# The second layer of a four-layer graph network: mask and maximum in one instruction per head, and a new order of the work around it

### Which function is being tuned?

```python
q = (x @ Wq + bq).reshape(b, n, H, HD)
k = (x @ Wk + bk).reshape(b, n, H, HD)
v = (x @ Wv + bv).reshape(b, n, H, HD)
scores = jnp.einsum('bqhd,bkhd->bhqk', q, k) / jnp.sqrt(jnp.float32(HD))
scores = scores + (1.0 - adj)[None, None, :, :] * -1000000000.0
attn = jax.nn.softmax(scores, axis=-1)
out = jnp.einsum('bhqk,bkhd->bqhd', attn, v).reshape(b, n, d)
return out @ Wo + bo
...
h = jnp.maximum(_layernorm(x, axis=-1), 0.0)
x = x + _L1_gnn_ref(h, adj, ...)
```

### Which lines change?

- Mask and maximum (`mask_scores`, `max_scores`) become one `tensor_tensor_reduce` per graph and head, 128x128 each, that reads the scores from PSUM, writes the masked scores to SBUF and the row maximum to `mx`: 32 per group in place of four masks and four maxima.
- TensorE makes the queries of f = 1 first and those of f = 0 last; ScalarE copies them in this order, and `q_done` is counted so.
- The output projection of a half is cut into its two graphs, which are put in different places.
- The first turn of probabilities of a group moves to the end of the group before, and the two copies of it on ScalarE as well; it waits for the copy of the values there.
- On ScalarE, the normalisation for the group after moves ahead of an exponential, the first exponential ahead of the copy of the turned activations, and the last exponential of a group into the next group.
- VectorE's sums and GpSimd's scaling are put in another order to match.

The diff; places where only the first and the last group are adapted are left out:

```diff
@@ -341,11 +341,14 @@
                     pe.wait_ge(S("masked"), 4 * g)
                 pe.wait_ge(hi_ready, g + G + 1)
                 pe.wait_ge(lo_ready, g + G + 1)
+                project_f(0, 1, q1_hi, q1_lo, "q_done")
                 if isinstance(g, int) and g == 0:
+                    project_f(0, 0, q1_hi, q1_lo, "q_done")
                     pe.wait_ge(S("fin0"), G)
                 for f in range(C):
                     project_f(2, f, k1_hi, k1_lo, "k_done")
-                    project_f(0, f, q1_hi, q1_lo, "q_done")
+                if not (isinstance(g, int) and g == 0):
+                    project_f(0, 0, q1_hi, q1_lo, "q_done")
             def scores(g, half):
@@ -388,14 +391,14 @@
                                           pr_t[:, C * b2 + f, r, :], start=True, stop=True)
                 m.then_inc(S("pv_done"), 1)
-            def project_o(p):
+            def project_o(p, b2, last):
                 pe.wait_ge(S("o_lo_ready"), p + 1)
                 if not (isinstance(p, int) and p == 0):
                     pe.wait_ge(S("fin1"), p)
-                for b2 in range(PB):
-                    m = proj_n(half_bank(7, b2), (o_hi, o_lo), nodes(b2), o1_hi, o1_lo)
-                m.then_inc(S("y_done"), 1)
+                m = proj_n(half_bank(7, b2), (o_hi, o_lo), nodes(b2), o1_hi, o1_lo)
+                if last:
+                    m.then_inc(S("y_done"), 1)
             def v1(g):
@@ -412,21 +415,24 @@
             def l1(g, first_o):
                 project_qk(g)
-                pe.wait_ge(S("v1_ready"), g)
-                turn_p(0, 2 * g - 2, 0)
+                turn_p(0, 2 * g - 2, 1)
                 scores(g, 0)
-                turn_p(0, 2 * g - 2, 1)
                 if first_o:
-                    project_o(2 * g - 3)
+                    project_o(2 * g - 3, 1, False)
                 apply_p(0, 2 * g - 2)
                 pe.wait_ge(S("pt_ready"), 8 * g - 4)
                 turn_p(1, 2 * g - 1, 0)
+                if first_o:
+                    project_o(2 * g - 3, 0, True)
                 turn_next(g)
                 turn_p(1, 2 * g - 1, 1)
+                project_o(2 * g - 2, 1, False)
                 scores(g, 1)
                 v1(g)
-                project_o(2 * g - 2)
                 apply_p(1, 2 * g - 1)
+                project_o(2 * g - 2, 0, True)
+                pe.wait_ge(S("v1_ready"), g + 1)
+                turn_p(0, 2 * g, 0)
             pe.wait_ge(su_lo, 1)
             project_qk(0)
@@ -434,6 +440,8 @@
             turn_next(0)
             scores(0, 1)
             v1(0)
+            pe.wait_ge(S("v1_ready"), 1)
+            turn_p(0, 0, 0)
             l1(1, False)
             with pe.Fori(2, G) as g:
                 l1(g, True)
...
@@ -673,19 +683,16 @@
             def mask_scores(g, half, b2):
                 p = 2 * g + half
-                dve.wait_ge(S("s_done"), p + 1)
                 if not (isinstance(g, int) and p < 1):
                     dve.wait_ge(S("shifted"), 2 * p + b2 - 1)
-                dve.tensor_tensor(sc[:, b2], ps[:, 0:R, b2 * C * N:(b2 + 1) * C * N].rearrange(
-                    "p r (f n) -> p r f n", f=C),
-                    maskb[:].unsqueeze(1).unsqueeze(1).broadcast_to([P, R, C, N]), ALU.add)\
-                   .then_inc(S("masked"), 1)
-
-            def max_scores(g, half, b2):
-
-                dve.wait_ge(S("masked"), 4 * g + 2 * half + b2 + 1)
-                dve.tensor_reduce(mx[:, b2, :], sc[:, b2].rearrange("p r f n -> p (r f) n"), AX_X,
-                                  ALU.max).then_inc(S("max_ready"), 1)
+                dve.wait_ge(S("s_done"), p + 1)
+                dve.nop(nofuse=True)
+                for r in range(R):
+                    for f in range(C):
+                        o = b2 * C * N + f * N
+                        i = dve.tensor_tensor_reduce(sc[:, b2, r, f, :], ps[:, r, o:o + N], maskb[:], 1.0, LEAST, ALU.add,
+                                                     ALU.max, mx[:, b2, r * C + f:r * C + f + 1])
+                i.then_inc(S("masked"), 1)
             def lo_1(n):
                 dve.wait_ge(hi_ready, n + 1)
@@ -718,28 +725,24 @@
                 stats(g + G + 2, *stats_args)
                 mask_scores(g, 0, 0)
                 mask_scores(g, 0, 1)
-                max_scores(g, 0, 0)
-                max_scores(g, 0, 1)
+                if has_y:
+                    add1(g - 2, 1, 2 * g - 3)
                 if has_o:
                     o_lo_part(2 * g - 2)
-                if has_y:
-                    add1(g - 2, 1, 2 * g - 3)
+                sum_probs(2 * g, 0, 0)
+                invert_sums(2 * g, 0, 0)
                 mask_scores(g, 1, 0)
-                max_scores(g, 1, 0)
                 mask_scores(g, 1, 1)
                 lo_1(g + G + 1)
-                max_scores(g, 1, 1)
-                sum_probs(2 * g, 0, 0)
-                invert_sums(2 * g, 0, 0)
                 sum_probs(2 * g, 0, 1)
-                if has_o:
-                    add1(g - 1, 0, 2 * g - 2)
                 invert_sums(2 * g, 0, 1)
                 sum_probs(2 * g + 1, 1, 0)
-                sum_probs(2 * g + 1, 1, 1)
                 if has_o:
                     o_lo_part(2 * g - 1)
                 invert_sums(2 * g + 1, 1, 0)
+                if has_o:
+                    add1(g - 1, 0, 2 * g - 2)
+                sum_probs(2 * g + 1, 1, 1)
                 invert_sums(2 * g + 1, 1, 1)
             l1(0, (2, S("fin0"), G), False, False)
@@ -947,38 +950,43 @@
                 act.activation(flat(vals[:, 0]), flat(ps[:, 4:6, :]), ACT.Copy).then_inc(S("v1_ready"), 1)
             def take_q(g, f):
-                act.wait_ge(S("q_done"), C * g + f + 1)
+                act.wait_ge(S("q_done"), C * g + C - f)
                 act.activation(buf_a[:, f, :], ps[:, f, :], ACT.Identity, bias=bqs_c[:, f:f + 1],
                                scale=float(HD) ** -0.5).then_inc(S("q_ready"), 1)
             def l1(g, nxt, first=False):
+                take_q(g, 1)
+                if first:
+                    take_q(g, 0)
+                else:
+                    exponent(2 * g - 1, 1, 1)
                 take_k(g, 0)
-                take_q(g, 0)
                 take_k(g, 1)
-                take_q(g, 1)
                 if first:
                     normalise(G + 1, 1)
                 else:
-                    for j in range(PB * C):
-                        take_turned(2 * g - 2, j)
+                    take_q(g, 0)
+                    take_turned(2 * g - 2, 2)
+                    take_turned(2 * g - 2, 3)
                     o_hi_part(2 * g - 2)
-                    for j in range(C):
-                        take_turned(2 * g - 1, j)
+                    take_turned(2 * g - 1, 0)
+                    take_turned(2 * g - 1, 1)
+                exponent(2 * g, 0, 0)
                 h_part(g + G + 1, 0)
                 if not first:
-                    for j in range(C, PB * C):
-                        take_turned(2 * g - 1, j)
-                exponent(2 * g, 0, 0)
+                    take_turned(2 * g - 1, 2)
+                    take_turned(2 * g - 1, 3)
+                normalise(g + G + 2, nxt)
                 exponent(2 * g, 0, 1)
                 act.wait_ge(S("v1_done"), g + 1)
                 hi_part(g + G + 1)
-                normalise(g + G + 2, nxt)
                 take_v(g)
                 exponent(2 * g + 1, 1, 0)
                 if not first:
                     o_hi_part(2 * g - 1)
-                exponent(2 * g + 1, 1, 1)
+                take_turned(2 * g, 0)
+                take_turned(2 * g, 1)
             act.wait_ge(su_dve, 3)
             l1(0, 2, True)
...
@@ -1146,7 +1153,7 @@
             def shift_scores(g, half, b2):
                 p = 2 * g + half
-                pool.wait_ge(S("max_ready"), 2 * p + b2 + 1)
+                pool.wait_ge(S("masked"), 2 * p + b2 + 1)
                 if not (isinstance(g, int) and p < 2):
                     pool.wait_ge(S("pt_done"), 4 * p - 8 + C * (b2 + 1))
                 pool.tensor_tensor(pr[:, half, b2].rearrange("p r f n -> p (r f) n"),
@@ -1162,13 +1169,14 @@
                 rstd_part(g + G + 2, xn_ready, g + G + 2)
                 for b2 in range(PB):
                     shift_scores(g, 0, b2)
+                scale_probs(2 * g, 0, 0)
                 pool.wait_ge(S("fin0"), g + 1)
                 add_row(g, bo_row, "bias1")
                 for b2 in range(PB):
                     shift_scores(g, 1, b2)
-                for half in range(2):
-                    for b2 in range(PB):
-                        scale_probs(2 * g + half, half, b2)
+                scale_probs(2 * g, 0, 1)
+                for b2 in range(PB):
+                    scale_probs(2 * g + 1, 1, b2)
             pool.wait_ge(su_dve, 4)
             l1(0)
```

(17 more changed lines are left out.)

### Where does the old version spend its time?

The page is one execution under the profiler, slowest core; times in us unless marked ns, Lnnn a source line. Parts: engine busy times, 40 slices in busy tenths (PEclk is TensorE's granted clock), DMA queues, the critical chain, the costliest instruction groups (busy, mean ns, idle before and its releaser), DMA issues.

```text
span 809.7 us, 18967 instructions
## 1 busy us (share of the span) xinstructions
PE 720.5 (89%) x6545; PEld 641.9 (79%) x6545; DVE 664.1 (82%) x1405; ACT 529.2 (65%) x870; POOL 502.0 (62%) x480
## 2 busy tenths in 40 slices
PE   5899999999689999999999999999788888877997
PEld 4888888888577888888888888888677777667997
DVE  4666667676778999999999999999489999969884
ACT  2655545545367777777777777777478888855662
POOL 1633232323178888998888888888445555546982
PEclk9999999999979999999999999999899999999999
DMA  7441000000000000000000000000000000001333
GB/s 226 154 130 51 0 0 0 0 0 0 1 2 1 2 0 0 0 0 0 0 0 0 0 0 0 0 0 0 1 1 0 0 0 0 0 1 53 130 104 130
DMA packets 20915, 19.97 MB, mean 25 GB/s; under 512 B 1696, under 2 KB 20768, under 8 KB 20896
## 3 DMA queue, kind: packets, MB, share of 16 engines
q1 hardware_dynamic: 20896, 19.73, 7.5%
HBM read 11.34 MB, written 8.39 MB: 24 GB/s over the span
## 4 chain that ended last, share of the span: by engine, by line
PE 46%; issue 22%; DVE 17%; ACT 6%; POOL 6%; DMA 1%; SPq 1%; DVEq 0%; POOLq 0%; ACTq 0%
PE ps L242 15%; PE ps L334 12%; PE ps L374 6%; PE ps L363 5%; DVE h_lo L692 4%; DVE st L568 3%; PE ps L524 3%; POOL rstd L1108 2%; PE ps L387 2%; PE ps L466 2%; ACT h_t L883 2%; ACT h_hi L887 2%; DVE xs L794 2%; PE ps L257 2%; DVE xs L800 2%
## 5 line engine op out<-in xcount | busy, mean ns | idle before, releaser
L1152 POOL TENSOR_TENSOR pr<-wstage,mx 128x1024 f32<-128x1024 f32 x64 | 120.8, 1898 | 41.7 <-DVE mx L687 41.7
L1159 POOL TENSOR_TENSOR pr<-pr,rinv 128x1024 f32<-128x1024 f32 x64 | 120.1, 1899 | 7.2 <-DVE rinv L703 7.2
L877 ACT ACTIVATE xn<-xs,nmr,rstd 128x256 f32 (+1 forms) x192 | 99.3, 590 | 7.0 <-POOL nmr L1111 7.0
L679 DVE TENSOR_TENSOR wstage<-ps,maskb 128x1024 f32<-128x1024 f32 x64 | 76.2, 1212 | 21.5 <-PE ps L363 21.5
L568 DVE BATCH_NORM_STATS2 st<-xs 128x6 f32 (+1 forms) x256 | 89.4, 411 | 5.4 <-DMA xs<-in_x_dram 4.4
L1103 POOL TENSOR_TENSOR veps<-mv,eps_c 128x4 f32<-128x4 f32 x64 | 25.5, 399 | 104.7 <-DVE mv L575 104.7
L930 ACT ACTIVATE pr<-pr 128x1024 f32<-128x1024 f32 x64 | 67.7, 1060 | 21.3 <-POOL pr L1152 21.3
L925 ACT ACTIVATE pr_t<-ps 128x512 f32<-128x512 f32 x128 | 69.6, 597 | 16.4 <-PE ps L374 16.4
L687 DVE TENSOR_REDUCE mx<-wstage 128x8 f32<-128x1024 f32 x64 | 76.2, 1211 | 0.5
L696 DVE TENSOR_REDUCE sums<-pr 128x8 f32<-128x1024 f32 x64 | 75.1, 1194 | 0.0
L374 PE MATMUL ps<-ident,pr 128*128 128x128 f32 x512 | 70.0, 280 | 3.5 <-POOL pr L1159 1.9
(11 more groups left out here) (154 smaller groups left out, 2047.9 us busy)
## 6 DMA issues: line engine op xcount, KB each, us to landing
xs<-in_x_dram SPq DMA_DIRECT2D x16, 512.0 KB, 3.5
out_dram<-xs SPq DMA_DIRECT2D x15, 512.0 KB, 2.9
out_dram<-xs SPq DMA_DIRECT2D x2, 256.0 KB, 2.2
wq<-in_L_gnn_Wq_dram SPq DMA_DIRECT2D x1, 256.0 KB, 3.8
wk<-in_L_gnn_Wk_dram SPq DMA_DIRECT2D x1, 256.0 KB, 4.1
wv<-in_L_gnn_Wv_dram SPq DMA_DIRECT2D x1, 256.0 KB, 4.0
w_o<-in_L_gnn_Wo_dram SPq DMA_DIRECT2D x1, 256.0 KB, 5.2
wstage<-in_L_gnn_Wq_dram SPq DMA_DIRECT2D x1, 256.0 KB, 5.4
```

Source lines behind the costliest of these rows:

```text
L679: dve.tensor_tensor(sc[:, b2], ps[:, 0:R, b2 * C * N:(b2 + 1) * C * N].rearrange("p r (f n) -> p r f n", f=C), maskb[:].unsqueeze(1).unsqu ...
L877: i = act.activation(xn[:, b, :], xg(g, b, 1), ACT.Identity, bias=nmr[:, 0, b:b + 1], scale=rstd[:, 0, b:b + 1])
L1152: pool.tensor_tensor(pr[:, half, b2].rearrange("p r f n -> p (r f) n"), sc[:, b2].rearrange("p r f n -> p (r f) n"), bcol(mx[:, b2, :], N) ...
L1159: pool.tensor_tensor(t, t, bcol(rinv[:, 2 * half + b2, :], N), ALU.mult).then_inc(S("prob_ready"), 1)
```

### What were the times without the change?

| what | value |
|---|---|
| median of three runs | 811.26 us (809.85 to 811.79) |
| profiled execution: time, span | 811.56 us, 809.7 us |
| busy in the span: PE, VectorE, ScalarE, GpSimd | 720.5, 664.1, 529.2, 502.0 us |
| one period of the second layer (one group) | 21.91 us |
| busy in such a period (440.56 to 462.47 us): PE, VectorE, ScalarE, GpSimd | 20.72, 20.38, 16.56, 18.89 us |
| granted TensorE clock in that period | 1.00 of full speed |
| mask (L679), 128x1024, 64 times | mean 1212 ns |
| maximum (L687), 128x1024, 64 times | mean 1211 ns |
| shift (L1152) and scaling (L1159) on GpSimd, 64 times each | mean 1898 and 1899 ns |
| fused multiply and maximum in the third layer (L766), 128x128, 64 times | median 287 ns |

### Did it help?

Slower: a run takes 1.4% more time than it did.

| | before | after |
|---|---|---|
| median, us (four runs each) | 810.96 (809.85 to 811.79) | 822.06 (821.37 to 823.92) |
| ratio, 95% interval | | 1.0141 (1.0122 to 1.0159) |
| span of the profiled execution, us | 809.7 | 819.4 |
| one period of the second layer, us | 21.91 | 23.09 |
| VectorE, GpSimd busy in such a period, us | 20.38, 18.89 | 19.14, 19.92 |

The changed kernel is slower by 1.4%. VectorE is busy for 1.24 us less in a period, and still the period grew.

What follows compares the result with a forecast made beforehand. The prediction took a chain of waits through TensorE, ScalarE and VectorE to set the second layer's 21.91 us period; 2.76 - 1.91 = +0.85 us over about 14 periods made +12 us, giving 823 us, range 810 to 833.

Steps and rivals of the forecast that it cites:

- Little of VectorE's relief lies on the chain; some 2 us come free: Second layer, mask and maximum: four passes of 4.5 us become sixteen fused of about 3.5 us; little shortens the chain.
- Three things come in ahead of the copy of the turned activations, two turns drop out: +0.85 us: First to second scores: rounding, two copies, exponential add 2.76 us; turns of 1.02 and 0.89 us leave; 0.85 us more.
- The rest of the chain stays: Second layer, from second scores back to first scores: every link is a wait or program order, length unchanged.
- TensorE's idle gap ahead of the projections, filled with turns of probabilities, gains nothing: TensorE's idle microsecond before the projections: turns fill it but begin only after VectorE's remainder is ready, so no gain.
- The ends of the stage are even; 14 periods at +0.85 us make 12 us: Whole second layer: about 14 full periods at +0.85 us add 12 us; ends of the stage count nothing.
- The strongest way to the other side: the freed VectorE shortens the period by 0.9 us, to 798 us: Second layer: less rigid ScalarE queue, freed VectorE and filled gap cut 0.9 us a period; faster by over 0.3%: 0.18.

### Why the prediction came out right in the time, and where its reasons failed

The main cause of the 11.1 us (810.96 to 822.06 us): in the second layer a period grew from 21.91 to 23.09 us, over 14 full periods +16.6 us, counted from remainder to remainder, of which the rest of the execution gave back 6.9 us; that leaves the 9.7 us by which the profiled span grew. Two things on the chain of waits make the 1.18 us: a longer way from the first to the second scores of a group (+0.79 us), and VectorE's remainder `h_lo` (what ScalarE's rounding of the turned activations leaves over; the next projections wait for it), which waits longer for GpSimd's shift, the subtraction of the row maximum from the scores (+0.42 us). With GpSimd's order changed so that nothing runs there during the remainder, the kernel took 813.3 us; with the chain from scores to scores shortened as well, 807.69 us, against 811.75 us before. That the forecast of 823 us lay so near is in part luck: two errors of its sum, told below, nearly cancel.

- **Little of VectorE's relief lies on the chain; some 2 us come free.** The price was right: a fused pass starts every 0.21 us, 16 of them take about 3.4 us, where the four passes took 4.5 us. That the relief leaves the chain alone was wrong. The fused passes put into the kernel before, with no other change, cost 0.72 us a period and 1.3% (822.68 us, 811.75 us before). The second maximum used to stand behind the remainder in VectorE's program and so kept GpSimd's second shift out of the remainder's way; fused, it is ready early, and the shift runs first. With one wait that holds this shift back until the remainder is done, the same kernel took 799.16 us (810.38 us before), its remainder 1.23 us in place of 2.81 us.
- **Three things come in ahead of the copy of the turned activations, two turns drop out: +0.85 us.** This held: +0.79 us by the chain. The pieces differ a little: on the chain the rounding, the copies and the exponential, which overlap by their ends, add 2.48 us and not 2.76 us, and the output projection, cut in two, takes 1.62 us and not 1.41 us, which the sum had at nothing. The size of the effect could be read from the diff and the rows because each link was a wait or the order of a program.
- **The rest of the chain stays.** This is the step that failed. The way from second scores back to first scores was to keep its length, but the remainder in it, with no change to it, went from 2.08 to 2.50 us. The new order puts a scaling ahead of GpSimd's bias addition and shift; the shift now begins 0.48 us ahead of the remainder in place of 0.93 us, so that the remainder waits longer for its end. The trace of the kernel before already held the sign: the remainder took 1226 ns in the one group where GpSimd was idle and 1544 to 2083 ns in the others. This agrees with the Trainium skill, page "SBUF — State Buffer", section "Who interferes with whom": a VectorE instruction with two inputs in SBUF contends with a GpSimd instruction that reads SBUF, and the later one blocks for the whole of the other. Here the remainder ended 1.09 us behind the shift's end before the change, not much less than the 1.23 us that it takes alone, and after the change the second shift, which began during the remainder, grew from 1897 to as much as 2892 ns.
- **TensorE's idle gap ahead of the projections, filled with turns of probabilities, gains nothing.** It did not while the remainder took 2.50 us. With GpSimd kept out of the way and the remainder at 1.23 us these turns, behind the copy of the values, ended last themselves, and set the period at 22.47 us.
- **The ends of the stage are even; 14 periods at +0.85 us make 12 us.** The count was right and the ends were not: in the trace the end of the remainder that opens the first full period came 1.8 us earlier, and from the one that closes the last to the end of the execution it took 5.1 us less. Part of that last group's work (its first turn, with the scaling ahead of it) now lies before that point; how the 5.1 us divide was not measured. So the period was sized too small, at +0.85 us for +1.18 us, and the ends, put at nothing, hid it: 4.6 us too little in the periods and 6.9 us too much at the ends, in a forecast of 823 us for 822.06 us. Counted from first masks in place of remainders, the periods grow by 15.5 us and the ends give back 5.8 us; the luck is the same.
- **The strongest way to the other side: the freed VectorE shortens the period by 0.9 us, to 798 us.** A gain of that size is there to be had, by another way than was told: fused passes in the old order, and the one wait on GpSimd, gave a period of 21.07 us and 799.16 us.

### What carries over to other kernels?

When an instruction goes or gets faster, ask what its lateness held back: here a late maximum kept a GpSimd instruction off a VectorE instruction on the chain, and an explicit wait had to take its place. An instruction whose duration differs from group to group with the same shape may be waiting inside its busy time; look for its shortest occurrence and for what the other engine did there. And follow each engine's program order through the diff: where an engine runs its program in order, whatever stands ahead of a link of the chain is part of the chain.

### What did the runs show of the hardware that was not expected?

A subtraction of two 128x1024 float32 tiles in SBUF takes 1.23 us on VectorE alone, and in the full periods from 1.35 to 2.82 us when a GpSimd instruction on SBUF that started before it still runs; in each such case read it ended about 1.1 us after that GpSimd instruction. GpSimd waits as well: a shift that began during the subtraction took up to 2892 ns in place of 1897 ns. The profile counts this waiting as busy time of the instruction that waits. Fused passes with one operand in PSUM kept their pitch of 0.21 us while GpSimd worked beside them, in line with the same section of the Trainium skill ("SBUF — State Buffer"), which says that a VectorE instruction with at most one SBUF input, outside the modes that use both port pairs, does not contend with GpSimd.
